# Attention and expert block on eight cores: one load queue, unpadded weights, wider score matmuls, six late PSUM banks

### What does this kernel compute?

```python
def attn(x, Wq, bq, Wk, bk, Wv, bv, Wo, bo):      # x: 4 x 1024 x 256
    q = heads(x @ Wq + bq)                        # 16 heads of 16
    k, v = heads(x @ Wk + bk), heads(x @ Wv + bv) # 2 key/value heads
    k_win, v_win = windows(k), windows(v)         # 64 keys around each token, zeros outside
    probs = softmax(einsum("bgrsd,bgswd->bgrsw", q, k_win))
    return einsum("bgrsw,bgswd->bgrsd", probs, v_win) @ Wo + bo

def ffn(x, router_w, router_b, expert_w):         # 16 experts, 256 x 256 each
    probs = softmax(x @ router_w.T + router_b)
    gate = top6_normalised(probs)
    return sum(x @ expert_w[e] * gate[:, e] for e in range(16)) / sum(gate)

x = x + attn(layernorm(x), ...)
x = x + ffn(layernorm(x), ...)
```

### What was edited?

- SyncE's queue issues all loads, in the order first two activation tiles, weights of head group 0, third tile, weights of group 1, the rest; the first tile has its own semaphore. Biases for the output and the router come after the first expert loads. The host lays x out by rows of a tile.
- Projection weights come without the zero columns. VectorE clears a padded tile `wp`; ScalarE (WQ) and VectorE (WK) copy the parts into it. Keys' columns are repeated four times on the chip.
- Queries are stored with the two sets side by side in blocks of 32 tokens; a score matmul has 64 stationary columns in place of 32, and there are half as many.
- The mask matmuls have the mask as stationary operand, on 64 rows each, alternating between upper and lower rows.
- Expert units behind the last ST use a ring of six banks, four of them the score banks; the last unit's second half uses a bank of `misc`.
- The epsilon of both layer norms is added on VectorE; the router product has four matmuls in place of six, and one more addition on VectorE. There are 15 filler steps in place of 20.
- `WHOLE` names the tiles whose probabilities would stay in one fp32 part; it is empty, so all tiles keep two fp16 parts.
- The lists of steps of every engine have a new order.

The diff without the lists of steps, host code and plain renamings:

```diff
+LN1_GROUPS = ((0, 1), (1, 2), (2, 3), (3, 5))
+GROUP_OF_ROWS = (0, 1, 2, 3, 3)
...
+W_Q = KC * HD
+W_V = W_Q + KC * SETS * RG * HD
+W_BK = W_V + KC * GROUPS * HD
+W_BQ, W_EDGE = W_BK + GROUPS, W_BK + GROUPS + GROUPS * SETS
 W0_ALL = W_EDGE + 2
-W1_ALL = W_SMALL + KC * EXPERTS
+W_R = W_V
+W1_ALL = W_R + KC * EXPERTS
...
+WHOLE = ()
...
+LATE = PE_ORDER.index(("ST", UNITS - 1))
+LATE_RING = [tag for tag in PE_ORDER[LATE:] if tag[0] == "M"]
+E_RING = [tag for tag in E_RING if tag not in LATE_RING]
+LATE_BANKS = 2 + RG
...
+        wp = sb("wp", [P, GROUPS, KC, GW], F32)
...
         def e_bank(tag):
+            if tag in LATE_RING:
+                n = LATE_RING.index(tag) % LATE_BANKS
+                return a_ps[:, n, :] if n < RG else e_ps[:, n - RG, :]
             return e_ps[:, E_RING.index(tag) % 2, :]
 
         def unit_bank(k, half):
             if k == LAST_M and half == 1:
-                return a_ps[:, 0, 0:DIM]
+                return misc[:, (len(M_RING)) % 2, 0:DIM]
...
-            sp.dma_start(xh[:, 0:2, :], x_in[0:2 * P, :].rearrange("(t p) d -> p t d", p=P)).then_inc(x_loaded[0], 16)
-            sp.dma_start(xh[:, 2, :], x_in[2 * P:3 * P, :]).then_inc(x_loaded[1], 16)
-            sp.dma_start(xh[:, 3, :], x_in[3 * P:4 * P, :]).then_inc(x_loaded[2], 16)
-            sp.dma_start(xh[0:HALO - 4 * P, 4, :], x_in[4 * P:HALO, :]).then_inc(x_loaded[2], 16)
+            sp.dma_start(xh[:, 0, :], x_in[:, 0:DIM]).then_inc(x_loaded[0], 16)
+            sp.dma_start(xh[:, 1, :], x_in[:, DIM:2 * DIM]).then_inc(x_loaded[1], 16)
+            sp.dma_start(w0[:, :], w0_in[:, :]).then_inc(w_loaded[0], 16)
+            sp.dma_start(xh[:, 2, :], x_in[:, 2 * DIM:3 * DIM]).then_inc(x_loaded[2], 16)
+            sp.dma_start(w1[:, :], w1_in[:, :]).then_inc(w_loaded[1], 16)
+            sp.dma_start(xh[:, 3:5, :], x_in[:, 3 * DIM:5 * DIM]).then_inc(x_loaded[3], 16)
...
                 if kind == "XRL":
-                    sp.dma_start(x1[:, :, :], x_in[HALF:HALF + BLOCK, :].rearrange("(t p) d -> p t d", p=P)).then_inc(xr_loaded, 16)
+                    sp.dma_start(x1[:, :, :], xr_in[:, :]).then_inc(xr_loaded, 16)
+                if kind == "ROWS":
+                    sp.dma_start(rows[:, :], rows_in.broadcast_to([P, B_ALL])).then_inc(rows_loaded, 16)
...
-                    nc.gpsimd.affine_select(out=far[:, :, :], in_=far[:, :, :], compare_op=ALU.is_ge, fill=FAR, base=0,
-                                            pattern=[[0, 1], [-1, SUB]], channel_multiplier=1).then_inc(masks_up, 1)
-                    pool.wait_ge(masks_up, 2)
-                    nc.gpsimd.affine_select(out=far[:, :, :], in_=far[:, :, :], compare_op=ALU.is_ge, fill=FAR, base=WINDOW - 1,
-                                            pattern=[[0, 1], [1, SUB]], channel_multiplier=-1).then_inc(masks_up, 1)
+                    for r in range(2):
+                        part = far[r * SUB:(r + 1) * SUB, :]
+                        pool.wait_ge(masks_up, 1 + r)
+                        nc.gpsimd.affine_select(out=part, in_=part, compare_op=ALU.is_ge, fill=FAR, base=0,
+                                                pattern=[[1, P]], channel_multiplier=-1).then_inc(masks_up, 1)
+                    for r in range(2):
+                        part = far[r * SUB:(r + 1) * SUB, :]
+                        pool.wait_ge(masks_up, 3 + r)
+                        nc.gpsimd.affine_select(out=part, in_=part, compare_op=ALU.is_ge, fill=FAR, base=WINDOW - 1,
+                                                pattern=[[-1, P]], channel_multiplier=1).then_inc(masks_up, 1)
...
-                    pool.wait_ge(ln1_mv, max(nth(DVE_ORDER, ("LA", n)) for n in range(lo, hi)))
-                    pool.wait_ge(zeroed, 1)
-                    nc.gpsimd.tensor_tensor(ve1[:, lo:hi], mv1[:, lo:hi, 1], eps[:, 0:hi - lo], ALU.add).then_inc(ln1_ve, 1)
-                    pool.wait_ge(ln1_ve, nth(POOL_ORDER, tag))
+                    pool.wait_ge(ln1_ve, nth(DVE_ORDER, ("LV", k)))
...
-            act.dma_start(w0[:, :], w0_in[:, :]).then_inc(w_loaded[0], 16)
-            act.dma_start(w1[:, :], w1_in[:, :]).then_inc(w_loaded[1], 16)
-            act.dma_start(rows[:, :], rows_in.broadcast_to([P, B_ALL])).then_inc(rows_loaded, 16)
...
+                if kind == "WQ":
+                    act.wait_ge(w_loaded[k], 16)
+                    act.wait_ge(zeroed, 1)
+                    nc.scalar.activation(wp[:, k, :, P:GW].rearrange("p c (b n) -> p c b n", n=QB)[:, :, :, ROW_K:ROW_K + HD],
+                                         raw_w[k][:, W_Q:W_V].rearrange("p (c b d) -> p c b d", c=KC, d=HD), ACT.Copy).then_inc(wq_laid, 1)
...
+            nc.vector.memset(v1[:, :, HD:HD + 1], 1.0)
+            nc.vector.memset(wp[:, :, :, :], 0.0)
...
+                if kind == "LV":
+                    lo, hi = LN1_GROUPS[k]
+                    dve.wait_ge(ln1_mv, max(nth(DVE_ORDER, ("LA", n)) for n in range(lo, hi)))
+                    dve.wait_ge(zeroed, 1)
+                    nc.vector.tensor_scalar(ve1[:, lo:hi], mv1[:, lo:hi, 1], EPS_LN, None, ALU.add).then_inc(ln1_ve, 1)
+                if kind == "WK":
+                    dve.wait_ge(w_loaded[k], 16)
+                    dve.wait_ge(zeroed, 1)
+                    own = wp[:, k, :, 0:P].rearrange("p c (b n) -> p c b n", n=QB)
+                    if k == 0:
+                        nc.vector.tensor_copy(own[:, :, :, ROW_V:QB], w0[:, W_V:W_BK].rearrange("p (c b d) -> p c b d", c=KC, b=RG))
+                    nc.vector.tensor_copy(own[:, :, :, ROW_K:ROW_K + HD],
+                                          raw_w[k][:, 0:W_Q].rearrange("p (c b d) -> p c b d", c=KC, b=1).broadcast_to([P, KC, RG, HD])).then_inc(wk_laid, 1)
...
-                    nc.vector.tensor_tensor(lg[:, k, 0:EXPERTS], misc_bank(tag)[:, 0:EXPERTS], rows[:, DIM:B_ALL], ALU.add).then_inc(lg_done, 1)
+                    nc.vector.tensor_tensor(lb[:, k, :], misc_bank(tag)[:, EXPERTS:2 * EXPERTS], rows[:, DIM:B_ALL], ALU.add).then_inc(lb_done, 1)
+                    dve.wait_ge(lb_done, nth(DVE_ORDER, tag))
+                    nc.vector.tensor_tensor(lg[:, k, 0:EXPERTS], misc_bank(tag)[:, 0:EXPERTS], lb[:, k, :], ALU.add).then_inc(lg_done, 1)
...
+                if tag in LATE_RING:
+                    n = LATE_RING.index(tag)
+                    if n < RG:
+                        pe.wait_ge(exp_done, UNITS)
+                        return
...
-                    for j in range(SETS):
-                        for s in range(P // QB):
-                            at = t * P + s * QB
-                            for b in range(RG):
-                                last = nc.tensor.matmul(a_ps[grp(s), b, j * KEYS:(j + 1) * KEYS], q[grp(b), g, j, at:at + QB],
-                                                        kst[grp(b), g, at:at + KEYS], start=True, stop=True)
+                    for s in range(P // QB):
+                        at, half, col = t * P + s * QB, s % 2, s // 2 * KEYS
+                        for b in range(RG):
+                            last = nc.tensor.matmul(a_ps[half * SUB:(half + 1) * SUB, b, col:col + KEYS], q[grp(b), g, at // QB, :, :],
+                                                    kst[grp(b), g, at:at + KEYS], start=True, stop=True)
                     last.then_inc(s_full, 1)
                 if kind == "MT":
                     pe.wait_ge(s_max, nth(DVE_ORDER, ("SM", k)))
-                    for j in range(SETS):
-                        last = nc.tensor.transpose(mb[:, j * P:(j + 1) * P], nm[:, k % 2, j, :], ident[:, :])
+                    for s in range(PER_TILE):
+                        last = nc.tensor.transpose(mb[:, s * P:(s + 1) * P], nm[:, k % 2, s, :], ident[:, :])
                     last.then_inc(mt_full, 1)
                 if kind == "SF":
                     wait_a(tag)
-                    pe.wait_ge(masks_up, 3)
+                    pe.wait_ge(masks_up, 5)
                     for b in range(RG):
-                        nc.tensor.matmul(a_ps[:, b, 0:PER_TILE * P], ident_b[:, :], far[:, :, :].broadcast_to([P, PER_TILE * SETS, SUB]), start=True, stop=False)
+                        half = slice(b % 2 * SUB, (b % 2 + 1) * SUB)
+                        one = ident_b[half, half].rearrange("p (s n) -> p s n", s=1).broadcast_to([SUB, PER_TILE * SETS, SUB])
+                        nc.tensor.matmul(a_ps[:, b, 0:PER_TILE * P], far[half, :], one, start=True, stop=False)
...
-                                                    qm[grp(b), k % 2, :, s * SUB:(s + 1) * SUB], start=False, stop=(s == PER_TILE - 1))
+                                                    qm[grp(b), k % 2, 2 * s:2 * s + 2, :, :].rearrange("p s j n -> p j s n"), start=False, stop=(s == PER_TILE - 1))
...
-                    parts = [(x, c, lo) for c in range(KC) for x, lo in ((x2_h, 0), (x2_h, EXPERTS), (x2_l, 0))]
-                    for n, (x, c, lo) in enumerate(parts):
```

(149 more changed lines are left out.)

42 lines of the change are left out of this document (19 added, 23 removed), and 64 rows, old and new, of tables (ACT_ORDER, DVE_ORDER, PE_ORDER, POOL_ORDER).

### Where does the old version spend its time?

One profiled execution on the slowest core, in us unless ns is written; L12 is line 12 of the kernel. 1 busy time (PEld: TensorE's weight loads), 2 busy tenths in 40 slices (PEclk: granted clock), 3 DMA queues, 4 the chain that ended last, 5 costly groups with the idle time before them and its releaser, 6 DMA issues.

```text
span 115.7 us, 3116 instructions; the slowest of 8 cores (112.4 to 115.7 us)
## 1 busy us (share of the span) xinstructions
PE 100.0 (86%) x1200; PEld 78.4 (68%) x1200; DVE 72.5 (63%) x200; ACT 49.1 (42%) x102; POOL 59.6 (52%) x72
## 2 busy tenths in 40 slices
PE   2981799969699989789599999989999999899980
PEld 1761787758478756658387878867788777577760
DVE  4025536977438699976997678946770659033682
ACT  2300157849196884087438656160246202522000
POOL 4006730882987397618614769939147344634400
PEclk9999589999999999999999999999999999999997
DMA  0988999982000000000000000000000000000202
GB/s 8 230 234 243 324 325 278 249 279 93 3 6 0 6 8 3 6 0 6 0 0 6 0 0 3 0 0 0 6 0 0 0 0 0 0 0 0 91 6 91
DMA packets 3486, 7.24 MB, mean 63 GB/s; under 512 B 336, under 2 KB 2064, under 8 KB 3472
## 3 DMA queue, kind: packets, MB, share of 16 engines
q1 hardware_dynamic: 3040, 6.10, 18.1%
q10 hardware_dynamic: 432, 0.95, 2.9%
HBM read 6.52 MB, written 0.52 MB: 61 GB/s over the span
## 4 chain that ended last, share of the span: by engine, by line
PE 65%; DVE 17%; issue 7%; DMA 6%; ACT 2%; POOL 1%; DVEq 0%; POOLq 0%; ACTq 0%
PE e_ps L846 32%; PE e_ps L761 7%; DMA xh<-x_in 6%; PE a_ps L799 4%; PE e_ps L750 4%; PE a_ps L779 4%; DVE ld L509 3%; PE misc L820 3%; PE a_ps L791 3%; DVE nm L590 2%; DVE acc L664 2%; PE misc L834 2%; PE misc L785 1%; DVE rw L556 1%; ACT prob L452 1%
## 5 line engine op out<-in xcount | busy, mean ns | idle before, releaser
L846 PE MATMUL e_ps<-we_h,x_h 128*128 128x512 f32 x62 | 25.7, 415 | 1.0 <-ACT tmp L486 1.0
L846 PE MATMUL e_ps<-we_h,x_l 128*128 128x512 f32 x62 | 24.5, 396 | 0.0
L846 PE MATMUL e_ps<-we_l,x_h 128*128 128x512 f32 x62 | 24.5, 395 | 0.0
L389 POOL TENSOR_TENSOR prob_l<-prob,prob_h 128x1024 f16<-128x1024 f32 x8 | 17.4, 2172 | 13.2 <-ACT prob_h L458 13.2
L486 ACT ACTIVATE tmp<-e_ps,gate 128x256 f32<-128x256 f32 x28 | 11.8, 473 | 18.1 <-PE e_ps L846 18.1
L402 POOL TENSOR_TENSOR acc_p<-acc_p,tmp 128x512 f32<-128x512 f32 x8 | 10.7, 1338 | 13.2 <-ACT tmp L486 13.0
L664 DVE SCALAR_TENSOR_TENSOR acc<-e_ps,gate,acc 128x256 f32<-128x256 f32 x24 | 11.6, 483 | 9.0 <-PE e_ps L846 4.7
L846 PEld LDWEIGHTS e_ps<-we_h,x_h 128*128 128x128 f32 x62 | 11.6, 188 | 5.5 <-ACT tmp L486 1.8
L382 POOL TENSOR_TENSOR we_l<-we_raw,we_h 128x512 fp32r<-128x512 f32 x8 | 10.3, 1289 | 6.9 <-ACT we_h L447 6.9
L846 PEld LDWEIGHTS e_ps<-we_h,x_l 128*128 128x128 f32 x62 | 11.6, 188 | 2.8
L846 PEld LDWEIGHTS e_ps<-we_l,x_h 128*128 128x128 f32 x62 | 11.7, 189 | 1.9
(11 more groups left out here) (119 smaller groups left out, 175.9 us busy)
## 6 DMA issues: line engine op xcount, KB each, us to landing
we_raw<-ew SPq DMA_DIRECT2D x8, 512.0 KB, 13.9
x<-x_in SPq DMA_DIRECT2D x1, 512.0 KB, 13.2
out<-y SPq DMA_DIRECT2D x4, 128.0 KB, 1.7
w<-w_in ACTq DMA_DIRECT2D x1, 400.0 KB, 8.3
w<-w_in ACTq DMA_DIRECT2D x1, 388.0 KB, 6.8
xh<-x_in SPq DMA_DIRECT2D x1, 256.0 KB, 7.0
xh<-x_in SPq DMA_DIRECT2D x2, 128.0 KB, 7.9
wo<-wo_in SPq DMA_DIRECT2D x1, 256.0 KB, 12.1
```

Of the source, the lines that this page charges most:

```text
L389: nc.gpsimd.tensor_tensor(prob_l2[:, k % 2], prob2[:, k % 2], prob_h2[:, k % 2], ALU.subtract).then_inc(pl_pool, 1)
L846: last = nc.tensor.matmul(eb, x[:, c, toks], w[:, 2 * g:2 * g + 2, c, :], start=(n == 0), stop=(n == len(parts) - 1))
```

### How long did it take before?

| what | value |
|---|---|
| device time, median of 3 runs | 119.16 us (118.39 to 120.89) |
| profiled execution: its own time | 117.57 us |
| its span on the slowest core (core 3) | 115.7 us |
| spans of the 8 cores | 112.4 to 115.7 us |
| busy: PE, DVE, POOL, ACT | 100.0, 72.5, 59.6, 49.1 us |
| matmuls on PE | 1200 |
| moved by DMA | 7.24 MB |

### What was predicted before the run?

TensorE was taken to bound the stretch where the change acts; 2.5 + 1.2 + 3.3 + 0.7 = 7.7 us gave 111.4 us, and an allowance for the router made it 111.0 us, range 106.5 to 116.5 us.

### What happened to the run time?

The edit saved 6.4% of the run time.

| | before | changed |
|---|---|---|
| device time, median | 120.03 us (118.39 to 122.73, 4 runs) | 111.0 us (110.68 to 111.38, 4 runs) |
| ratio to before | 1 | 0.936, 95% interval 0.927 to 0.944 |
| span of the slowest core in the profile | 115.7 us | 108.4 us |
| spans of cores at full clock in it | 112.4 to 113.6 us | 102.5 to 103.7 us |
| PE busy, matmuls | 100.0 us, 1200 | 95.3 us, 926 |

The page of the kernel after, slowest core (core 5): busy time, the clock granted in 40 slices, the longest DMA issues.

A forecast was written before the change was run, and what follows sets the result against it.

The forecast's parts named there:

- The start: Before the first transpose: one queue and smaller weights bring activations in two to three microseconds earlier, taken as 2.5 us.
- The clock: First eight query matmuls, 2.05 us against 1.09 us later: a shorter pause keeps the clock up, taken as 1.2 us.
- The size of a score stage: Attention units: a score stage holds PE for 0.89 us; 0.35 us comes off each of eight.
- The reading behind it: Score stages: issue limits the many tiny matmuls, so half as many instructions, each over twice the columns, save time.
- The mask: Attention units: a mask stage holds PE for 0.44 us; four matmuls paired on two row halves save 0.2 us in each of eight.
- A quarter of it turns into waits: 3.3 us: Middle, DVE busy 9.65 of 10 us: a quarter of 4.4 us of saved PE work becomes waits, leaving 3.3 us.
- the fear that VectorE would set the middle: Part of the rival: DVE with its new copies sets the middle; not faster, about 120.5 us; chance of within 2% 0.09.
- The banks: Late in the kernel, PE busy 9.46 of 10 us: six banks win back 0.5 us or a little over.

### Why was the prediction right in its sum and wrong in its terms?

The prediction was 111.0 us and the median 111.0 us, and the direction and the bottleneck were right. That the number was hit exactly is luck: the sum came out by terms that missed on both sides.

**Main cause.** The gain is made in the attention body, between the first and the last exponential: on a core at full clock it fell from 41.6 to 33.0 us, while the part behind it stayed (52.6 and 52.9 us). Two things made it, each of several microseconds: the score and mask stages hold TensorE for less time, and the new order of steps, with six banks, removes most of its waits. Cores at full clock, over all runs, give a ladder. The kernel before took 112.5 to 113.1 us in the median on three chips. With only the new loads, unpadded weights and router products it took 111.7 us (one core); with wide scores and paired masks added, 108.7 us (seven cores); with six banks added, 105.8 and 107.2 us (two cores); with the new step lists, 103.2 to 104.4 us. With only the scores narrow again such cores took 107.35 us, on a chip where the kernel with only the old loads took 103.3. In time of the whole kernel, only the scores narrow took 112.52 us and only the step lists old 112.19 us, on a chip where the kernel with only the loads undone took 107.25. With scores, masks, lists and banks undone and the new loads kept, the whole kernel took 120.72 us, as slow as before (1.027 of it, 1.005 to 1.048).

**The start (put at 2.5 us, by activations that land two to three microseconds earlier) was over-sized.** The activations came even earlier: first use at 3.85 us in place of 7.87, and the first exponential in the median core at 16.4 us in place of 19.2. What the forecast left out is the next thing in line. VectorE's first selection needs masks that GpSimd prepares behind the layer norm of the third tile, ready at 12.7 us, and at 13.2 us with the old loads. So with the two queues and the joined first load put back the first exponential was only 0.3 to 0.5 us later in the median core, and the kernel took 108.74 us beside 109.82 us on the same chip: queue and order bring nothing that shows. The rest of the head start stands with the smaller weight loads, which no run puts back. At the end of the kernel it was worth less than at its start: with only loads, weights and router new, cores of like clock took 0.6 to 1.5 us less than before, and the slowest core nothing less (120.72 us). Whether the masks ahead of that layer norm would win more was not tried.

**The clock (1.2 us) failed.** The fall at the start is gone: the first eight query matmuls take 1.13 us in place of 2.05. But on the slowest core the clock fell at 43.2 us, for 6.8 us at 1.2 GHz, half of the 2.4 GHz; an expert unit takes 2.86 us in it in place of about 1.4. Ahead of it PE had been idle 1.3 and 1.4 us in two stretches of 4 us (28 to 36 us). Five of eight cores had a fall in the profiled run, against four before, and the slowest core sets the time. Over the four runs, cores at a mean clock of 0.96 to 0.972 took 107.3 us in the median, those at full clock 103.2 us. The Trainium skill ("TensorE: Matmul & The Clock Gate", "What's actually happening") says that the default state is throttled and activity releases it; the idle stretches ahead of this fall agree with that. They are no full account: a core that kept the clock had one such stretch too, 1.25 us idle of 4 (36 to 40 us).

One thing does go with the falls. In three profiles of the changed kernel, ten of the eleven cores whose clock fell had, ahead of the fall and between 20 and 30 us, a gap of 1.1 to 2.7 us on TensorE for which the profile shows no wait; of the thirteen that kept it two had one. With the old loads put back, two of the four falls came without such a gap, so it is not the whole cause either, and no run tests it.

**The size of a score stage (0.35 us off) was right**, from 0.89 us to between 0.52 and 0.66, mostly under 0.6. The reading behind it, that the count of instructions limits it and not the area of the array, is borne out in the main: 32 instructions over tiles twice as large take 0.66 us at most at full clock, 64 over small ones 0.89 us. It is not the count alone, as half of it would give 0.45 us; the time of one instruction rose from 14 ns to 16 ns and more. The Trainium skill ("TensorEngine Tiling (Array Packing)", "Available Configurations") gives 8 tiles of 32 x 64 and 16 of 32 x 32; by area alone half as many instructions would have gained nothing, which is not what the traces show. **The mask (0.2 us off) was over-sized**: 0.44 to 0.32 us, 0.12 us.

**"A quarter of it turns into waits: 3.3 us" is the step that failed most, and to the other side.** It let a quarter of 4.4 us saved on TensorE be lost in waits. TensorE's waits in the body did not grow, they fell from 4.9 to 1.4 us. The forecast took the new lists for a mere adaptation. With the old lists and all else new, PE was idle for 6.95 us in the body, and VectorE was busy for 34.7 us of it against 25.3 us; 6.5 us of that idle time were waits for VectorE. So the fear that VectorE would set the middle was justified for the old order, and the lists are what removed it.

**The banks were under-sized where they could be measured**: put at 0.7 us, they gave 2.0 us with the old lists, 112.19 us with six and 114.15 us with two. In the new lists up to five units are open at once, so these lists exist only with such a ring.

**Why the sum was still right:** on cores at full clock the change is worth more than the 7.7 us of the sum, 10.0 us between the medians of the two profiles (113.0 to 103.0 us) and 8.7 us on each of two other chips. The clock fall on the slowest core takes a part back, so that its span fell by 7.3 us.

### What carries over to other kernels?

Before crediting an earlier landing, look for the next thing that the same stage needs: here a chain of small GpSimd operations took over, and data used 1.5 us earlier (3.85 against 5.35 us) brought the first exponential forward by 0.5 us at most and the end not at all. Look, too, at what stands ahead of such a chain in its engine's fixed list. Where engines follow fixed lists, a shorter stage and a new order are one change: undo each alone, as both can be worth the same. When one engine has many tiny matmuls, count instructions before area. With eight cores, the one with the worst clock sets the time, so compare cores of like clock.

### What did the runs show of the hardware that was not expected?

A short VectorE operation can last as long as a GpSimd operation beside it. With all of the change, on its slowest core, the timeline of DVE and that of POOL:

```profile
62.07 2.00 DVE L558 TENSOR_SCALAR ld<-lg,m 128x16 f32<-128x16 f32 x1
...
64.18 1.22 DVE L681 TENSOR_TENSOR o<-osum,rden 128x128 f32<-128x128 f32 x1
```

```profile
61.89 2.15 POOL L435 TENSOR_TENSOR prob_l<-prob,prob_h 128x1024 f16<-128x1024 f32 x1
64.00 1.26 POOL L446 TENSOR_TENSOR acc_p<-acc_p,tmp 128x512 f32<-128x512 f32 x1
```

An operation on 16 elements of each partition, 0.25 us in the median, takes 2.00 us and ends at 64.07 us, with GpSimd's at 64.04. The next one, a product of 128 x 128 elements, takes 1.22 us in place of 0.28 at its shortest and ends at 65.40 us, with GpSimd's at 65.26. Both read SBUF alone. This agrees with the Trainium skill ("SBUF — State Buffer", "Who interferes with whom"), by which some VectorE operations share a port pair with GpSimd and whoever comes first keeps it for the whole instruction. The row maxima, which read PSUM, were not stretched: each of the eight took 0.68 to 0.69 us, also the two that began beside such subtractions, at 40.60 and 42.71 us.

The second is the spread of the clock. One and the same kernel, run again, had 7 of 32, 18 of 40 and 16 of 32 cores at a granted clock of 0.995 or more on three chips (111.0, 110.57 and 109.82 us), and with the old loads 27 of 32 and 18 of 32 on two (107.25 and 108.74 us). A single comparison across chips would have credited the old loads with 3.75 us.
